# Unread products in three TensorE waits at the head of layer 1, and zero-padded weights for the compressed keys and values

## The chip, the cores and the metric

The kernel runs on one core of a Trainium2 chip. The metric is the device time of one execution, in microseconds (us). The core has four computing engines, each with its own queue: TensorE (PE; its weight loads are listed apart as PEld), VectorE (DVE), ScalarE (ACT) and GpSimd (POOL); SyncE (SP) issues transfers. They wait for each other through semaphores only.

## What is computed

Two layers over x of shape [4, 512, 128], all in float32. Each layer is `x + attention(xn) + ffn(xn)`, with xn the layer norm of x. Layer 0 has attention with silu weights over 8 heads and a feed-forward part with four-bit blocks. Layer 1, cut to what matters here:

```python
nq  = _rms(x @ w_cq, g_qnorm)            # 96 columns
ckv = _rms(x @ w_ckv, g_kvnorm)          # 32 columns
q_nope, q_rope = nq @ w_dq_nope, rope(nq @ w_dq_rope)     # 16 heads of 32 and 64
k_nope, v1 = ckv @ w_dk_nope, ckv @ w_dv                  # 16 heads of 32 each
k_rope = rope(x @ w_krope) / 16
scores = x @ w_imp;  idx = sort(top_k(scores, 32));  sel = x[idx]
ks, vs = rope(sel @ w_selk), sel @ w_selv
kw, vw = rope(x @ w_wink), x @ w_winv
out = g0 * attn(q, k1, v1, causal) + g1 * attn(q, ks, vs) + g2 * attn(q, kw, vw, causal)
return out @ w_proj
```

After it come eight experts (top 2 by a router), and the sum goes to the output.

## The kernel before

One batch (512 tokens, four tiles of 128) is one turn of a loop on each engine; there are four turns. A turn has layer 0, then the head of layer 1, then four groups of four heads with five windows each, then the experts. The order in each queue is written out by hand: the strings `ORDER`, `EXTRA`, `START` and `END` give, engine by engine, the operations by short names, and `fills` (L1239 on) issues the one that is named on PE. Every filling of a PSUM bank first waits until the bank's filling four places earlier has been read; the four banks 4 to 7 go round in this way. A product of float32 operands stands in the trace as two PE records, so an x2 there is one product.

The head of layer 1 on PE (L1452 to L1469) goes as follows. PE waits for `w_in`, `pool_init` and the normed rows `xn` (DVE). XNT transposes xn, ACT copies it to `xnT`. Four products with `wcat` (CAT; compressed queries, compressed keys and values, router) follow into banks 0 and 1; then KA and KB (window keys, weights `wwink`), the importance row with `wimp_row` into bank 2, the gate logits into bank 3 (L1464), then KRA, KRB (`wkr`), KN3 and V3 (`wwinv`). ACT and DVE form from CAT the scaled rows `cn` (DVE L955, L956). CT transposes cn once `cn_ready` has come, ACT copies it to `cT`: rows 0 to 95 of cT are nq, rows 96 to 127 are ckv. From cT come QA, QB, QN (96 rows, weights in `wqk`), KN1 (32 rows, L1281) and V1 (32 rows, four products, one for each tile of tokens, L1284). After CT's rows DVE works on the choice of the 32 tokens (L964 to L979) and only then turns the first queries (L786 to L793); V1 takes the bank of QA, so it waits for DVE L790. RANK (two small products) and the scores of the first window, S(0,0), follow; S(0,0) also waits for L793.

DVE's queue in the head: the mean of xnT, the copies of KA and KB, the largest gate logit (L945, which ends in `gmax_ready`), the copy of KRA (L719), the root-mean-square chain (L950 on), cn, the choice, the turned queries. POOL turns KA and KB (L545 to L552) and then KRA and KRB while DVE is at this chain.

`wqk` is one tile of 128 rows: rows 0 to 95 hold the weights of the queries, rows 96 to 127 those of KN1 (`wk_nope`) and V1 (`wv_all`), so that these share their rows with ckv in cT.

Of the kernel before, what the change touches and what calls it, by code (L numbers as in the profile page):

```python
# [20 lines left out]
P = 128  # L21
# [22 lines left out]
H1, NOPE, ROPE, VH = 16, 32, 64, 32  # L44
QK = NOPE + ROPE
QL, KVL, KEEP = 96, 32, 32
# [107 lines left out]
OPS = {engine: operations(engine) for engine in ORDER}  # L154
# [34 lines left out]
def program(nc, t):  # L189

    with ExitStack() as ctx:
        def sb(name, shape, dt=F32):
            return ctx.enter_context(nc.sbuf_tensor(name, shape, dt))
# [4 lines left out]
        bank = [ctx.enter_context(nc.psum_tensor(f"bank{i}", [P, 512], F32)) for i in range(8)]  # L198
# [22 lines left out]
        ident = cst[:, C_ID:C_ID + P]  # L221
# [5 lines left out]
        cosT = sb("cosT", [P, S])  # L227
# [14 lines left out]
        wqk = sb("wqk", [P, H1 * QK])  # L242
        wq_rope = wqk[0:QL, 0:H1 * ROPE].rearrange("p (x h n) -> p x h n", x=2, h=H1)
        wq_nope = wqk[0:QL, H1 * ROPE:].rearrange("p (h n) -> p h n", h=H1)
        wk_nope = wqk[QL:P, 0:H1 * NOPE].rearrange("p (h n) -> p h n", h=H1)
        wv_all = wqk[QL:P, H1 * NOPE:H1 * 2 * NOPE].rearrange("p (h n) -> p h n", h=H1)
        wkr = sb("wkr", [P, 2, GH, ROPE // 2])
        wselk = sb("wselk", [P, 3, H1, 32])
        wselv = sb("wselv", [P, H1 * VH])
# [46 lines left out]
        cT = sb("cT", [P, S])  # L296
# [73 lines left out]
        def bc(ap, shape):  # L370
            return ap.broadcast_to(shape)
# [13 lines left out]
        def read(key, b):  # L385
            engine, n = READ[key]
            return s["ring_" + engine], (FIRST if engine == "act" else 0) + b * READS[engine] + n
# [26 lines left out]
        def values_out(key):  # L414
# [4 lines left out]
            if len(WINDOWS[u]) == 1:  # L419
# [15 lines left out]
                  (wwinv[:, :, :], t["L1_attn_w_winv"].rearrange("k (h n) -> k h n", h=H1)),  # L435
                  *((wq_rope[:, x], t["L1_attn_w_dq_rope"].rearrange("k (h x n) -> k x h n", h=H1, x=2)[:, x]) for x in range(2)),
                  (wqk[0:QL, H1 * ROPE:], t["L1_attn_w_dq_nope"]),
                  (wqk[QL:P, 0:H1 * NOPE], t["L1_attn_w_dk_nope"]),
                  (wqk[QL:P, H1 * NOPE:H1 * 2 * NOPE], t["L1_attn_w_dv"]),
                  *((wselk[:, x], t["L1_attn_w_selk"].rearrange("k (h x n) -> k x h n", h=H1, x=3)[:, x]) for x in (A_, B_, N_)),  # L440
                  (wselv[:, :], t["L1_attn_w_selv"]),
                  (wproj[:, :, :], t["L1_attn_w_proj"].rearrange("(g k) n -> k g n", k=P))]
# [45 lines left out]
        def _(pool):  # L488
            for n in STARTED:
                pool.sem_inc(s[n], FIRST)  # L490
            for n in ("eg_ready", "fuse_ready"):
# [6 lines left out]
            pool.wait_ge(s["pool_init"], 4)  # L498
            pool.affine_select(out=earlier[:, :, :], in_=earlier[:, :, :], compare_op=ALU.is_gt, fill=0.0, base=0,
                               pattern=[[P, TT], [-1, S]], channel_multiplier=1).then_inc(s["pool_init"], 1)  # L500

            pool.wait_ge(s["rope_in"], 32)
            for f in range(2):
# [711 lines left out]
        def _(pe):  # L1215
            def mm(out, l, r, start=True, stop=True):
                return pe.matmul(out, l, r, start=start, stop=stop, skip_group_check=True)  # L1217
# [24 lines left out]
            def fills(key, b):  # L1242
# [35 lines left out]
                elif kind in ("KRA", "KRB"):  # L1278
                    ins = mm(ps[:, :], flat(wkr[:, "AB".index(kind[2])]), xnT[:, :])
                elif kind == "KN1":  # L1280
                    ins = mm(ps[:, :], flat(wk_nope[:, heads, :]), cT[QL:P, :])  # L1281
                elif kind == "V1":
                    for tt in range(TT):
                        ins = mm(ps[:, tile(tt)], cT[QL:P, tile(tt)], flat(wv_all[:, heads, :]))  # L1284
                elif kind == "V3":
                    for tt in range(TT):
                        ins = mm(ps[:, tile(tt)], xnT[:, tile(tt)], flat(wwinv[:, heads, :]))
# [50 lines left out]
            def scores(g, u, b):  # L1338

                pe.wait_ge(*exps(b, g, u))  # L1340
                if u == 0:
                    if g == 0:
                        pe.wait_ge(s["q_turned"], b + 1)
                        pe.wait_ge(s["pre_done"], b + 1)
                        pe.wait_ge(s["srow_copied"], b + 1)
                    pe.wait_ge(*turned(("ropeK", g) if g == 0 else max([("ropeK", g), ("ropeQ", g)], key=ROPES.index), b))
                    for w in reads([("QN", g), ("KN3", g)], b):
                        pe.wait_ge(*w)
                if u == 2:
                    if g == 0:  # L1350
                        pe.wait_ge(*turned(("ropeR", 0), b))
                    pe.wait_ge(*read(("KN1", g), b))
                for x in (N_, A_, B_):
                    for a, q, c0, w in WINDOWS[u]:
                        for r in range(GH):
                            rows = slice(32 * r, 32 * r + 32)
                            keys = (k1 if a == 0 else kw)(g, x)
                            mm(bank[r][:, c0:c0 + w], q1(g, x)[rows, q * P:(q + 1) * P], keys[rows, 0:w], x == N_ and c0 == 0, False)
                tiles = [(c0 + w) // P - 1 for _, _, c0, w in WINDOWS[u]]
                for r in range(GH):  # L1360
                    out = b4[r][:, tiles[0]:tiles[-1] + 1:max(tiles[-1] - tiles[0], 1), :]
                    mm(out, ident_b[:, :], bc(mask_b[:, :].rearrange("p (a n) -> p a n", a=1), [P, len(tiles), P]), False, True).then_inc(s["s_ready"], 1)

            pe.wait_ge(s["xq_ready"], 1)
            for tt in range(TT):
# [3 lines left out]
            with pe.Fori(0, B) as b:  # L1369
# [80 lines left out]
                ins.then_inc(s["down_done"], 1)  # L1450

                pe.wait_ge(s["w_in"], LOADED)  # L1452
                pe.wait_ge(s["pool_init"], 5)
                fills(("XNT", 0), b)
                pe.wait_ge(*read(("XNT", 0), b))
                for tt in range(TT):
# [5 lines left out]
                mm(bank[2][:, :], wimp_row[:, :], xnT[:, :]).then_inc(s["srow_ready"], 1)  # L1462
                pe.wait_ge(s["mean_ready"], b + 1)
                mm(bank[3][:, 0:3], mean_rep[:, :], wgate[:, :]).then_inc(s["gl_ready"], 1)  # L1464
                for key in OPS["pe"]["start"][3:8]:
                    fills(key, b)
                pe.wait_ge(*read(("CT", 0), b))
                for key in OPS["pe"]["start"][8:]:
                    fills(key, b)  # L1469
                for g in range(NG):  # L1470
                    for u in range(NW):
# [98 lines left out]
```

## Time and profile before

| | us |
|---|---|
| median of 3 runs | 1253.39 |
| lowest, highest | 1250.27, 1256.86 |
| the profiled execution | 1254.82 |
| its span, first to last instruction | 1253.1 |

Over the span PE is busy 88%, DVE 66%, ACT 48% and POOL 29% of the time. The granted clock of TensorE has two levels, 2.4 GHz (1.00 in the rows) and 1.2 GHz (0.50); its mean over the span is 0.94. A slice of the page is 31.3 us long; the four heads of layer 1 begin at about 66, 372, 676 and 980 us.

### The profile page before, as it was taken

What the parts mean: (1) busy time and instruction counts of PE and PEld (TensorE: products, weight loads), DVE (VectorE), ACT (ScalarE), POOL (GpSimd) and SP (SyncE); (2) the same over time, 40 slices, a digit from 0 to 9 for tenths busy, and PEclk for the clock granted to TensorE, in tenths of its full rate; (3) what the DMA queues carried; (4) which work ended last, traced back from release to release, by engine and by line L of the source; (5) the groups of instructions that cost most, each with busy time, mean ns of one, the idle gap of its engine ahead of it and who ended that gap; (6) DMA issues with size and microseconds to landing.
All of it is one profiled execution on the core that took longest, in us unless ns stands there. A gap on an engine that the chain in (4) does not pass through costs nothing.

```text
span 1253.1 us, 29470 instructions
## 1 busy us (share of the span) xinstructions
PE 1098.7 (88%) x10317; PEld 735.0 (59%) x10317; DVE 830.4 (66%) x1974; ACT 602.3 (48%) x1700; POOL 364.6 (29%) x289
## 2 busy tenths in 40 slices
PE   2768999989966999999977799998997689999898
PEld 2435666765633567666554366776664347667655
DVE  6775657665677576676666757657677666676657
ACT  2523655553352455556235256556425435556542
POOL 2453253200035614510003463250003334514000
PEclk7878999999986999999998799999998879999999
DMA  8600000001200000000110000000021000000002
GB/s 132 129 1 10 2 2 2 2 2 40 73 1 0 10 2 2 2 2 6 56 53 2 9 2 2 2 2 2 10 68 37 1 9 2 2 2 2 2 25 61
DMA packets 45307, 24.02 MB, mean 19 GB/s; under 512 B 20704, under 2 KB 43560, under 8 KB 45136
## 3 DMA queue, kind: packets, MB, share of 16 engines
q1 hardware_dynamic: 40880, 20.31, 7.1%
q8 instruction: 90, 1.47, 0.5%
q10 hardware_dynamic: 4272, 1.70, 0.5%
q14 instruction: 65, 0.53, 0.2%
HBM read 20.93 MB, written 1.40 MB: 18 GB/s over the span
## 4 chain that ended last, share of the span: by engine, by line
PE 51%; issue 31%; DVE 12%; POOL 2%; DMA 2%; ACT 1%; DVEq 0%; SPq 0%; POOLq 0%; ACTq 0%
PE bank L1217 39%; PE bank L1264 9%; DVE probT L708 2%; DVE arena L910 2%; DMA bias<-ext_dram 1%; PE bank L1327 1%; DVE nmax L778 1%; POOL qy L567 1%; POOL og L558 1%; POOL og L560 1%; DVE og L734 0%; DVE rs L624 0%; PE bank L1321 0%; DVE rs L623 0%; DVE p L964 0%
## 5 line engine op out<-in xcount | busy, mean ns | idle before, releaser
L1098 ACT ACTIVATE prob<-bank,nmax 128x128 f32<-128x128 f32 (+3 forms) x512 | 263.2, 528 | 103.4 <-DVE nmax L778 63.8
L1217 PE MATMUL bank<-arena 32*128 32x384 f32 (+3 forms) x3328 | 267.5, 459 | 27.9 <-DVE arena L910 25.4
L778 DVE TENSOR_REDUCE nmax<-bank 128x1 f32<-128x128 f32 (+2 forms) x384 | 172.2, 505 | 130.3 <-PE bank L1217 130.0
L1217 PEld LDWEIGHTS bank<-arena 32*128 32x128 f32 x3328 | 153.3, 191 | 114.7 <-issue 45.4
L1264 PE MATMUL bank<-cst,prob 128*128 128x128 f32 x1280 | 175.7, 278 | 15.0 <-ACT prob L1098 10.2
L1054 ACT ACTIVATE probT<-bank 128x512 f32<-128x512 f32 x176 | 101.8, 599 | 149.0 <-PE bank L1264 149.0
L1264 PEld LDWEIGHTS bank<-cst,prob 128*128 128x128 f32 x1280 | 142.9, 142 | 46.2 <-ACT prob L1098 32.6
L558 POOL TENSOR_TENSOR og<-og 128x512 f32<-128x512 f32 x16 | 20.3, 1268 | 432.9 <-DVE og L734 279.0
L1217 PE MATMUL bank<-xnT,wexp 128*128 128x512 f32 x256 | 115.2, 592 | 0.0
L708 DVE COPY probT<-bank 128x512 f32<-128x512 f32 x144 | 95.8, 684 | 18.0 <-PE bank L1264 18.0
L1098 ACT ACTIVATION_READ_ACCUMULATOR prob<-bank,nmax 128x1 f32 x512 | 105.4, 206 | 0.0
L1217 PE MATMUL bank<-probT,arena 128*32 128x128 f32 x2560 | 87.7, 278 | 12.7 <-DVE probT L708 12.7
L1199 ACT ACTIVATE arena<-bank 128x512 f32<-128x512 f32 x64 | 37.8, 597 | 125.4 <-PE bank L1217 125.3
L775 DVE TENSOR_REDUCE nmax<-bank 128x2 f32<-128x512 f32 x64 | 42.1, 684 | 69.6 <-PE bank L1217 69.6
L1217 PEld LDWEIGHTS bank<-probT,arena 128*32 128x32 f32 x2560 | 65.7, 110 | 35.8 <-issue 17.5
L1217 PE MATMUL bank<-cT,wqk 96*128 96x512 f32 (+1 forms) x128 | 80.6, 738 | 3.1 <-ACT cT L1082 3.1
L545 POOL TENSOR_TENSOR arena<-arena,cosT 128x512 f32<-128x512 f32 x32 | 40.6, 1269 | 135.5 <-DVE arena L717 119.1
L1217 PEld LDWEIGHTS bank<-xnT,wexp 128*128 128x128 f32 x256 | 46.5, 190 | 47.8 <-issue 46.9
L997 DVE TENSOR_TENSOR arena<-arena,bank 128x512 f32<-128x512 f32 x64 | 42.9, 687 | 42.0 <-ACT arena L1199 38.9
L1217 PEld LDWEIGHTS bank<-wexp,arena 128*128 128x128 f32 x512 | 61.2, 192 | 14.5 <-issue 14.5
L1217 PE MATMUL bank<-wexp,arena 128*128 128x128 f32 x512 | 62.6, 275 | 4.2 <-DVE x L736 4.2
L567 POOL TENSOR_TENSOR qy<-hq,qs 128x1408 f32<-128x1408 f32 x4 | 10.4, 2590 | 169.1 <-DVE pause L900 169.1
(270 smaller groups left out, 1718.7 us busy)
## 6 DMA issues: line engine op xcount, KB each, us to landing
wexp<-L_ffn_kernel_gating_EDF SPq DMA_DIRECT2D x32, 128.0 KB, 2.3
wexp<-L_ffn_kernel_up_EDF SPq DMA_DIRECT2D x32, 128.0 KB, 2.2
wexp<-L_ffn_kernel_down_EFD SPq DMA_DIRECT2D x32, 128.0 KB, 2.2
bias<-ext_dram SPq DMA_DIRECT2D x8, 256.0 KB, 10.8
xs<-x_next ACTq DMA_DIRECT2D x4, 256.0 KB, 2.7
out<-x SPq DMA_DIRECT2D x4, 256.0 KB, 3.8
wwink<-L_attn_w_wink SPq DMA_DIRECT2D x3, 256.0 KB, 4.7
wselk<-L_attn_w_selk SPq DMA_DIRECT2D x3, 256.0 KB, 4.6
```

The lines of the kernel that those rows point to most:

```text
L545: pool.tensor_tensor(by[0], half[0], cos, ALU.mult)
L558: pool.tensor_tensor(og[:, 0], og[:, 0], og[:, 1], ALU.add).then_inc(s["pool_step"], 1)
L708: ins = dve.tensor_copy(probT[:, int(kind[1]), :], ps)
L775: ins = dve.tensor_reduce(nmax[:, r, :], bank[r][:, :].rearrange("p (k n) -> p k n", k=2), AX_X, ALU.max, negate=True)
L778: ins = dve.tensor_reduce(nmax[:, r, k:k + 1], bank[r][:, c0:c0 + w], AX_X, ALU.max, negate=True)
L910: ins = dve.tensor_tensor(sbias[:, n % 3, c0:c0 + w], bank[RING[n % len(RING)]][:, c0:c0 + w], bias[:, h, 0:w], ALU.add)
L997: dve.tensor_tensor(fuse[:, j, f, :], esg[:, f, :], bank[2 + f][:, :], ALU.mult).then_inc(s["fuse_ready"], 1)
L1054: ins = act.activation(probT[:, int(kind[1]), :], ps, ACT.Copy)
L1098: ins = act.activation(prob[:, r, c0:c0 + w], bank[r][:, c0:c0 + w], ACT.Exp, bias=nmax[:, r, k:k + 1], accum_out=sums[:, g % 2, a, q, r:r ...
L1199: act.activation(esg[:, f, :], bank[f][:, :], ACT.Silu).then_inc(s["esg_done"], 1)
L1217: return pe.matmul(out, l, r, start=start, stop=stop, skip_group_check=True)
L1264: ins = pe.transpose(ps[:, tile(k)], prob[:, r, tile(k)], ident)
```

## The change

Three places in PE's queue get products whose result nobody reads: the identity as weights, `cosT` (128 x 512) as the other operand, written whole into a bank. Five stand ahead of XNT (bank 7), five between V3 and CT (bank 3, behind a wait for `gmax_ready`, after which nobody reads the gate logits there any more), three between KN1 and V1 (bank 3).

The weights of KN1 and V1 move out of wqk to a tile of their own, `wkv`, of 128 rows. Rows 96 to 127 hold them; rows 0 to 95 are set to zero by one new memset on POOL in the setup. KN1 and V1 then run over all 128 rows of cT, in all four groups; the zeros cancel the rows of nq. The waits for `pool_init` on PE go from 5 to 6.

```diff
+        wkv = sb("wkv", [P, 2, H1, NOPE])
+        wk_nope, wv_all = wkv[:, 0], wkv[:, 1]
-        wk_nope = wqk[QL:P, 0:H1 * NOPE].rearrange("p (h n) -> p h n", h=H1)
-        wv_all = wqk[QL:P, H1 * NOPE:H1 * 2 * NOPE].rearrange("p (h n) -> p h n", h=H1)
...
-                  (wqk[QL:P, 0:H1 * NOPE], t["L1_attn_w_dk_nope"]),
-                  (wqk[QL:P, H1 * NOPE:H1 * 2 * NOPE], t["L1_attn_w_dv"]),
+                  (wk_nope[QL:P], t["L1_attn_w_dk_nope"].rearrange("k (h n) -> k h n", h=H1)),
+                  (wv_all[QL:P], t["L1_attn_w_dv"].rearrange("k (h n) -> k h n", h=H1)),
...
+            pool.memset(wkv[0:QL, :, :, :], 0.0).then_inc(s["pool_init"], 1)
...
-                    ins = mm(ps[:, :], flat(wk_nope[:, heads, :]), cT[QL:P, :])
+                    ins = mm(ps[:, :], flat(wk_nope[:, heads, :]), cT[:, :])
...
-                        ins = mm(ps[:, tile(tt)], cT[QL:P, tile(tt)], flat(wv_all[:, heads, :]))
+                        ins = mm(ps[:, tile(tt)], cT[:, tile(tt)], flat(wv_all[:, heads, :]))
...
+            def keep_busy(n, times):
+                for _ in range(times):
+                    mm(bank[n][:, :], ident, cosT[:, :])
...
-                pe.wait_ge(s["pool_init"], 5)
+                pe.wait_ge(s["pool_init"], 6)
+                keep_busy(7, 5)
                 fills(("XNT", 0), b)
...
-                for key in OPS["pe"]["start"][3:8]:
+                for key in OPS["pe"]["start"][3:7]:
                     fills(key, b)
+                pe.wait_ge(s["gmax_ready"], b + 1)
+                keep_busy(3, 5)
+                fills(("CT", 0), b)
                 pe.wait_ge(*read(("CT", 0), b))
-                for key in OPS["pe"]["start"][8:]:
+                for key in OPS["pe"]["start"][8:12]:
+                    fills(key, b)
+                keep_busy(3, 3)
+                for key in OPS["pe"]["start"][12:]:
                     fills(key, b)
```

The first place, PE's queue at the end of layer 0 and the start of the head, before. `wd_T` is the down projection of layer 0, L1291 is XNT, `wcat` is CAT, `wwink` x2 is KA and KB.

```order
L1445 MATMUL bank<-cst,xqT 128x128 x4
L1217 MATMUL bank<-wd_T,arena 128x128 x6
L1289 ISA
L1291 MATMUL bank<-cst,xn 128x128 x4
L1455 REGISTER_ALU
L1217 MATMUL bank<-wcat,xnT 128x136 x4
L1217 MATMUL bank<-xnT,wwink 128x512 x2
```

The same place now:

```order
L1453 MATMUL bank<-cst,xqT 128x128 x4
L1219 MATMUL bank<-wd_T,arena 128x128 x6
L1219 MATMUL bank<-cosT,cst 128x512 x5
L1291 ISA
L1293 MATMUL bank<-cst,xn 128x128 x4
L1464 REGISTER_ALU
L1219 MATMUL bank<-wcat,xnT 128x136 x4
L1219 MATMUL bank<-xnT,wwink 128x512 x2
```

The five products stand ahead of XNT and of its wait for xn; the rest keeps its order.

The second place, PE's queue from V3 (`wwinv`) over CT (L1295, now L1297) to QA, before:

```order
L1217 MATMUL bank<-wwinv,xnT 128x128 x4
L1256 REGISTER_ALU
L1295 MATMUL bank<-cst,cn 128x128 x4
L1467 REGISTER_ALU
L1256 REGISTER_ALU
L1217 MATMUL bank<-cT,wqk 128x512
```

The same place now:

```order
L1219 MATMUL bank<-wwinv,xnT 128x128 x4
L1219 MATMUL bank<-cosT,cst 128x512 x5
L1258 REGISTER_ALU
L1297 MATMUL bank<-cst,cn 128x128 x4
L1479 REGISTER_ALU
L1258 REGISTER_ALU
L1219 MATMUL bank<-cT,wqk 128x512
```

Five products stand between V3 and CT, ahead of CT's wait for cn.

The third place, from the end of the queries' products to RANK, before. The `cT,wqk` row is QN and KN1, `wqk,cT` is V1, `issel` and `selbefore` are RANK.

```order
L1217 MATMUL bank<-cT,wqk 128x512 x2
L1256 REGISTER_ALU
L1217 MATMUL bank<-wqk,cT 128x128 x4
L1217 MATMUL bank<-issel,cst 128x4
L1217 MATMUL bank<-selbefore,ones 128x4
```

The same place now:

```order
L1219 MATMUL bank<-cT,wqk 128x512
L1219 MATMUL bank<-cT,wkv 128x512
L1219 MATMUL bank<-cosT,cst 128x512 x3
L1258 REGISTER_ALU
L1219 MATMUL bank<-wkv,cT 128x128 x4
L1219 MATMUL bank<-issel,cst 128x4
L1219 MATMUL bank<-selbefore,ones 128x4
```

KN1 and V1 read `wkv`, and three products stand between them, ahead of V1's wait for the turned queries.

## Rows read from the trace of the kernel before

**Rows 1.** The page: granted TensorE clock in 40 slices (tenths of full), chain shares by engine.
```profile
PEclk7878999999986999999998799999998879999999
...
PE 51%; issue 31%; DVE 12%; POOL 2%; DMA 2%; ACT 1%; DVEq 0%; SPq 0%; POOLq 0%; ACTq 0%
```

**Rows 2.** Timeline of PE, batch 0: start us, length us, what, [idle before <-what ended it].
```profile
70.75 1.11 PE L1291 MATMUL bank<-cst,xn 128*128 128x128 f32 x4 [4.97 <-DVE xn L643]
72.55 2.18 PE L1217 MATMUL bank<-wcat,xnT 128*128 128x136 f32 x8 [0.69 <-ACT xnT L1080]
74.53 2.35 PE L1217 MATMUL bank<-xnT,wwink 128*128 128x512 f32 x4
...
77.71 1.96 PE L1217 MATMUL bank<-xnT,wkr 128*128 128x512 f32 x4
...
80.37 1.05 PE L1217 MATMUL bank<-wwinv,xnT 128*128 128x128 f32 x8
...
87.66 6.29 PE L1217 MATMUL bank<-cT,wqk 96*128 96x512 f32 x8 [0.76 <-ACT cT L1082]
97.60 2.07 PE L1217 MATMUL bank<-wqk,cT 32*128 32x128 f32 x8 [3.65 <-DVE arena L790]
...
105.98 0.47 PE L1217 MATMUL bank<-mask_b,ident_b 128*128 128x128 bf16 x4
```

**Rows 3.** Timeline of PE, batch 1, the same columns.
```profile
380.49 2.96 PE L1217 MATMUL bank<-xnT,wwink 128*128 128x512 f32 x4
...
384.29 1.96 PE L1217 MATMUL bank<-xnT,wkr 128*128 128x512 f32 x4
...
392.39 0.64 PE L1295 MATMUL bank<-cst,cn 128*128 128x128 f32 x4 [4.39 <-DVE cn L956]
393.79 7.48 PE L1217 MATMUL bank<-cT,wqk 96*128 96x512 f32 x8 [0.76 <-ACT cT L1082]
404.18 2.07 PE L1217 MATMUL bank<-wqk,cT 32*128 32x128 f32 x8 [2.91 <-DVE arena L790]
...
411.30 0.40 PE L1217 MATMUL bank<-mask_b,ident_b 128*128 128x128 bf16 x4
```

**Rows 4.** Stretches: A:B length, PE busy (records), granted clock, DMA share, GB/s.
```profile
65.80:68.60 2.80, 0.00 (x0) 1.00 0.00 0
68.70:75.40 6.70, 3.96 (x14) 0.50 0.00 1
75.50:85.60 10.10, 5.92 (x22) 1.00 0.00 0
85.80:92.40 6.60, 5.83 (x10) 0.50 0.01 1
96.00:106.10 10.10, 8.50 (x38) 0.50 0.09 26
375.90:382.60 6.70, 5.20 (x15) 0.50 0.01 1
404.20:409.90 5.70, 5.70 (x28) 0.50 0.15 46
708.00:713.70 5.70, 5.70 (x28) 0.50 0.16 46
1011.90:1020.80 8.90, 8.90 (x42) 0.50 0.10 29
```

**Rows 5.** Timeline of DVE, batch 0.
```profile
78.85 0.69 DVE L719 TENSOR_SCALAR arena<-bank 128x512 f32<-128x512 f32 x1 [0.55 <-PE bank L1217]
```

**Rows 6.** Timeline of POOL in the setup.
```profile
2.57 0.95 POOL L495 MEMSET v0z<- 128x1024 f32 x1
...
7.41 1.94 POOL L505 COPY arena<-arena 128x128 f32<-128x128 f32 x8
```

**Rows 7.** Timeline of the weight loads around KN1, QB, KN3 of group 1, batch 0.
```profile
125.19 0.30 PEld L1217 LDWEIGHTS bank<-cT,wqk 96*128 96x128 f32 x2 [0.76 <-issue]
125.72 0.19 PEld L1217 LDWEIGHTS bank<-xnT,wwink 128*128 128x128 f32 x1 [0.24 <-issue]
```

## The prediction

> **What bounds the kernel now.** I read the page first, then PE's timeline at the heads of layer 1, then the granted clock in stretches, then DVE beside PE. The page [rows 1] says that the chain which ended last lies on PE for 51% of the span, and that the clock is below its full level in the slices where a head of layer 1 lies (and in the first ones). The reader should see the same pattern in the timeline of every batch [rows 2, 3]: PE stands idle three times, each time for DVE. In batch 0 it waits 4.97 us for xn ahead of XNT, in batch 1 (the other heads read alike) 4.39 us for cn ahead of CT, and 2.91 us (3.65 in batch 0) for the turned queries ahead of V1. The stretches [rows 4] show what the clock does with that. In the first 2.8 us of the first wait it is still 1.00; from 68.7 to 75.4 it is 0.50, so XNT, CAT and part of KA run at 1.2 GHz. From 75.5 to 85.6 it is 1.00, through the second wait, and falls as that ends: 85.8 to 92.4 is at 0.50, all of it CT and query products. It is at 0.50 again from 96.0 to 106.1, that is through V1, RANK and S(0,0).
>
> Which of these low stretches lies on the path? The first does. After XNT, PE runs without a break to KRA, and DVE waits for KRA (0.55 us idle, released by PE, at 78.85 [rows 5]); everything up to cn hangs on that copy. KRA starts at 384.29 and CT at 392.39 [rows 3], 8.10 us that belong to DVE and ACT. The second does not: after cn DVE does the choice of the tokens, and V1 starts 11.79 us after CT in batch 1 (392.39 to 404.18) because DVE gets to L790 only then; QA and QB, which DVE needs, are done half way through that time even at 0.50. The third does: V1, RANK and S(0,0) are PE's own, and DVE waits for the scores.
>
> **The first wait.** Five products are 10 records. One product of 512 columns takes 0.87 us at full clock (KRA, KRB and KN3 take 80.37 - 77.71 = 2.66 us [rows 2]), so the five take 4.35 us and end 0.6 us before xn is there. They begin right behind layer 0's last product, with the clock at 1.00 [rows 4], and leave idle pieces of 0.6 and 0.7 us only. So I take it that XNT, CAT and KA run at full clock. What that is worth:
> XNT: 1.11 us at 0.50; four transposes at 1.00 take 0.64 (CT, batch 1 [rows 3]): 0.47.
> CAT: 2.18 us for eight records; V3, eight records of nearly the same size, takes 1.05 at 1.00 [rows 2]: 1.1.
> KA to KRA: three products and the gate logits at full clock, 3 x 0.87 + 0.14 = 2.75 us. In batch 0 it takes 77.71 - 74.53 = 3.18, in batch 1 384.29 - 380.49 = 3.80: 0.43 and 1.05. Batches 2 and 3 read like batch 1.
> Sum: 2.0 in batch 0 and 2.6 in each of the three others, **9.8 us**. It comes through if nobody else is late at KRA: DVE's earlier inputs (KA, KB, the logits) come from the same run of PE and move with it, and so does CAT, behind which ACT has its squares.
>
> **The second wait.** The fill has 4.35 us of work in 4.39 us. V3's last record is counted to its modelled end, though the next product can start before that, so some 0.2 us are left. A wait for gmax_ready is new; behind it on PE are the fill and CT, and DVE has finished L946 before KRA's copy, long before V3 ends, so it costs nothing. CT, QA, QB, QN and KN1 then run at 1.00: the eight records take 3.5 us and not 7.48 [rows 3]. On the path that is **0**, since V1 is released by DVE. Were the fill late by some tenths, it would cost nothing either, as QA and QB have several us to spare before DVE wants them.
>
> **The third wait.** QA starts 1.4 us after CT, KN1 ends 3.5 later, the fill of three adds 2.6: 7.5 us. V1's release stays at 11.79. So PE is idle for 4.3 us, longer than before (2.91 and 3.65), when the slow products filled more of it. The first wait of 4.97 us let the clock fall [rows 4], the second of 4.39 did so as it ended, and the present third ones of 2.91 and 3.65 run into a low clock too. So I don't count on 1.00 at V1. What is left is when it rises again. V1 is issued at 404.18 and the stretch to 409.9 is at 0.50 in batch 1, the same in batch 2 (708.0 to 713.7); in batches 0 and 3 it lasts to 106.1 and 1020.8, some 8.6 us after V1 [rows 4]: a mean of 7.2 us. What did PE do in that time? V1 uses 32 of 128 rows. For full rows the nearest case is batch 0's head: CAT starts at 72.55 and the clock is up by 75.5, 2.9 us later; in batch 1 CAT starts 2.0 us ahead of KA, at 378.5, and the clock is up after 382.6, 4.1 us later; with 96 rows QA's group starts at 87.66 and the clock is up after 92.4, 4.9 us. With all rows active in V1, but RANK's tiny products between, I take 5.2 us, 2.0 earlier than now. Each us of earlier rise is worth 0.45: V1 to the mask takes 105.98 - 97.60 = 8.38 us where it rose at 8.6, and 411.30 - 404.18 = 7.12 where it rose at 5.8 [rows 2, 3], 1.26 us for 2.8. So 0.9, say 1.0 us in a head, **4.0 us** in four. Bounds: 0 (the rise comes as before), and on the other side a clock that never falls: 8.38 and 7.12 would become about 4.2 (half of 8.38), which gives 2 x 4.2 + 2 x 2.9 = 14.2 us.
>
> **The padding elsewhere.** KN1 and V1 also run for groups 1 to 3 of each batch, 12 times each, between other products. Neither the number of records nor their columns change. In the row of weight loads [rows 7] the load for QB begins at 125.19, when KN1's stream is over, with 0.11 us of PE's time before QB's second half, while the load for KN3 (128 rows behind 96) is hidden. So a change of rows seems to cost 0.1 us here, and all-row products may save it or move it: -0.1 to +0.1 for each of 24 KN1 and V1 in the later groups, -2.4 to +2.4 us, and I take 0, as the change from or to 96 rows remains beside it.
> The Trainium skill, page "TensorE: Matmul & The Clock Gate", Part 3, says that a weight load overlaps a running matmul only where the two use different row groups. By that rule padding is a loss, since KN1's rows 96 to 127 and QB's rows 0 to 95 are disjoint and their loads would be hidden now. The rows show the reverse for this very pair; by the rule the sum would be 2.4 us worse at most.
>
> **Setup.** The memset has 1024 columns like that of v0z, 0.95 us [rows 6]. Behind it in POOL's queue are the rope copies (7.41 to 9.35), which would end at 10.3; PE transposes them behind xn's transposes, after 12 us in the trace, and the masks of the bias wait for transfers until 32 us. Cost 0. Without that cover it would be 1 us once.
>
> **The sum.** 1254.8 (the profiled execution, 1.4 above the median) - 9.8 - 0 - 4.0 = 1241.0 us. I do not take the 1.4 off again: when the clock falls and rises differs from batch to batch, so the two numbers differ by that chance.
>
> **The rivals.**
> (a) *Only the first wait gives.* The rise in the third comes no sooner, since the idle time before V1 is longer than now. 1254.8 - 9.8 = 1245.0.
> (b) *The clock holds through the third wait too.* For it: 2.8 us of idling were at 1.00 in the first wait, and 4 us in the second. Against it: 2.91 us in batch 1 ended low, though that wait began low. 1254.8 - 9.8 - 14.2 = 1230.8.
> (c) *The fills themselves become the wait.* If the clock is at 0.50 when a fill begins, five products take 8.7 us where 4.39 are idle. In the second wait CT is 4.3 us late, then 1.8 to QA, 6.9 for the queries and KN1 (eight records of 0.86), 5.2 for the third fill: V1 could start 18.2 us after cn and not 11.8, 6.4 us late in each head, +25.6. Less the first wait's gain that is 1270.6. It decides on the clock at the start of a fill; the stretches show 1.00 at the two places where five are put, in all that I read, so this is unlikely.
> (d) *The gain is lost on the way,* because POOL's turning of KA and KB, which shares the time with DVE's short steps, falls differently on them, or a later stretch of low clock (the slices show others) comes at a worse place. The head's 9.8 then shrinks to some 3: 1251.
>
> **How the numbers follow.** My forecast, first wait in full and a part of the third, has 0.62: 1241.0, with its own bounds 1237 to 1244. (a) 0.15, (b) 0.08, (c) 0.04, (d) 0.11. The range is 1232 to 1248: it holds the forecast and (a) with the spread of the padding and of the runs, and most of the way to (b). A measurement of this kernel can tell about 0.5% (6.3 us) from no change. Faster by more than that is below 1247.1: the forecast, (a), (b) and a little of (d), 0.86. Within it: most of (d), 0.09. Slower: (c) and a remainder, 0.05.
>
> **What would show it.** Right: XNT about 0.64 us and CAT about 1.1 in all four batches, KA to KRA about 2.75; 10 filling records ending just before XNT and before CT; CT at 8.1 us after KRA and V1 11.8 us after CT, as now; the low stretch at V1 ending some 5 us after V1 starts. Wrong: a fill at 0.85 us a record, CT starting later than 8.2 us after KRA, V1 later than 11.8 after CT, or V1 at 1.05 us, which would be (b).

## The result, and the profile after

| | before | changed |
|---|---|---|
| median of 20 runs each, us | 1250.88 | 1246.92 |
| lowest to highest, us | 1248.94 to 1256.86 | 1240.82 to 1250.66 |
| ratio of the two, with its interval | | 0.9961 (0.9946 to 0.9975) |
| the profiled execution, us | 1254.82 | 1249.13 |
| its span, mean granted clock | 1253.1, 0.940 | 1247.3, 0.958 |

The change is faster by 0.4%, some 5 us (3 to 7). The forecast was 13.8 us less against the profiled execution; the two profiled executions lie 5.7 us apart. The profiled execution before lies 3.9 us above its median, that of the change 2.2 us above. The 20 executions of the change differ from each other: the fastest, 1240.82 us, had a mean granted clock of 0.971, the profiled one 0.958. So the rows below tell of one execution that was low for longer than most.

Timeline of PE, batch 0 of the changed kernel, the columns as in [rows 2]:

```profile
65.72 4.46 PE L1219 MATMUL bank<-cosT,cst 128*128 128x512 f32 x10
70.86 0.66 PE L1293 MATMUL bank<-cst,xn 128*128 128x128 f32 x4 [0.68 <-DVE xn L645]
72.20 1.19 PE L1219 MATMUL bank<-wcat,xnT 128*128 128x136 f32 x8 [0.69 <-ACT xnT L1082]
73.23 1.88 PE L1219 MATMUL bank<-xnT,wwink 128*128 128x512 f32 x4
...
75.94 1.96 PE L1219 MATMUL bank<-xnT,wkr 128*128 128x512 f32 x4
...
79.49 4.46 PE L1219 MATMUL bank<-cosT,cst 128*128 128x512 f32 x10
84.06 0.63 PE L1297 MATMUL bank<-cst,cn 128*128 128x128 f32 x4
85.45 2.84 PE L1219 MATMUL bank<-cT,wqk 96*128 96x512 f32 x6 [0.76 <-ACT cT L1084]
88.12 1.02 PE L1219 MATMUL bank<-cT,wkv 128*128 128x512 f32 x2
88.98 2.74 PE L1219 MATMUL bank<-cosT,cst 128*128 128x512 f32 x6
95.85 2.08 PE L1219 MATMUL bank<-wkv,cT 128*128 128x128 f32 x8 [4.13 <-DVE arena L792]
...
103.94 0.44 PE L1219 MATMUL bank<-mask_b,ident_b 128*128 128x128 bf16 x4
```

Up to V1 it reads as forecast: XNT 0.66 and CAT 1.19 us (1.11 and 2.18 in [rows 2]), KRA 5.08 us after XNT where it was 6.96 (7.57, 7.57 and 7.51 in the other batches), CT 8.1 us after KRA, V1 11.8 us after CT. V1 itself takes 2.08 us as before, and V1 to the mask 8.09 us. Stretches of the changed kernel, columns as in [rows 4]:

```profile
66.00:93.00 27.00, 23.48 (x72) 1.00 0.00 1
94.00:104.00 10.00, 8.15 (x37) 0.50 0.10 28
...
346.50:356.60 10.10, 7.16 (x40) 0.50 0.01 2
397.70:407.80 10.10, 8.42 (x40) 0.50 0.10 28
558.10:561.40 3.30, 3.30 (x32) 0.50 0.00 0
```

The two low stretches of the head's first part are gone, from 66 to 93 us the clock is 1.00. The third is there, in all four heads of this execution, and lasts until 8.2 to 8.7 us after V1's start. The low stretch in layer 0 (346.5 to 356.6) is longer than in the trace before (10.2 us, where it was 6.8), and one near 558 us, at the end of the attention of batch 1, is new.

To compare kernels I use four numbers of each batch, all differences of starts in PE's timeline. "The mask" is the product with `mask_b` that ends the scores S(0,0); S(0,1), the scores of the second window, to the first expert product is called the attention below. The rows for batches 0, 1, 2, 3:

| | XNT to KRA | V1 to the mask of S(0,0) | S(0,1) to the first expert product | CAT to CAT of the next batch |
|---|---|---|---|---|
| before | 6.96, 7.57, 7.57, 7.51 | 8.38, 7.11, 7.11, 8.38 | 175.7, 174.1, 174.1, 175.7 | 305.96, 303.79, 303.90 |
| changed | 5.09 in all | 8.09 in all | 175.28 in all | 303.53, 303.58, 303.76 |

Head, first part: 1.87 + 2.48 + 2.48 + 2.42 = 9.3 us less. V1 to the mask: 0.3 less twice, 1.0 more twice, 1.4 us more in all. Attention: 0.4 less twice, 1.2 more twice, 1.4 more. The rest is layer 0, 0.1 to 0.2 more in batches 1 to 3, and the start. That makes the 5.8 us between the spans. A whole batch, CAT to CAT, is as long as before but for the first.

### The profile page after: what moved, and what is told of

It reads as the page before. It is cut to its first block, busy times and chain, and to the rows that moved or that the text cites. A ratio compares the mean times of both kernels' runs of the same rounds, so it can differ in the third digit from the quotient of the medians.

```text
span 1247.3 us, 29679 instructions
## 1 busy us (share of the span) xinstructions
PE 1120.5 (90%) x10421; PEld 747.0 (60%) x10421; DVE 830.7 (67%) x1974; ACT 602.4 (48%) x1700; POOL 365.6 (29%) x290
## 4 chain that ended last, share of the span: by engine, by line
PE 49%; issue 32%; DVE 12%; POOL 2%; DMA 2%; ACT 1%; DVEq 1%; SPq 0%; POOLq 0%; ACTq 0%
PE bank L1219 38%; PE bank L1266 9%; DVE probT L710 2%; DVE arena L912 2%; DMA bias<-ext_dram 1%; PE bank L1329 1%; DVE nmax L780 1%; POOL qy L569 1%; POOL og L560 1%; POOL og L562 1%; DVE x L738 0%; DVE og L736 0%; DVE rs L626 0%; DVE rs L625 0%; PE bank L1323 0%
## 5 line engine op out<-in xcount | busy, mean ns | idle before, releaser
L1219 PE MATMUL bank<-arena 32*128 32x384 f32 (+3 forms) x3328 | 274.6, 468 | 25.7 <-DVE arena L912 23.3
L1219 PEld LDWEIGHTS bank<-arena 32*128 32x128 f32 x3328 | 155.8, 195 | 115.0 <-issue 47.6
L569 POOL TENSOR_TENSOR qy<-hq,qs 128x1408 f32<-128x1408 f32 x4 | 10.4, 2588 | 169.3 <-DVE pause L902 169.3
L912 DVE TENSOR_TENSOR arena<-bank,bias 128x512 f32<-128x512 f32 (+3 forms) x128 | 53.1, 481 | 5.7 <-PE bank L1219 4.6
```

Source lines behind the costliest of these rows:

```text
L912: ins = dve.tensor_tensor(sbias[:, n % 3, c0:c0 + w], bank[RING[n % len(RING)]][:, c0:c0 + w], bias[:, h, 0:w], ALU.add)
```

## The experiments

My first theory was the prediction's: the gain is that of the first wait, padding is free. The rivals were that the padding or the other fills carry the gain, and that a late or slow fill becomes the wait.

All ratios below are to the kernel before, run beside each; its own median was between 1250.9 and 1253.8 us from one set of runs to the next, so a difference of 2 to 3 us between medians of different sets says nothing. The row numbers come from one profiled execution of each kernel. The table of all stands at the end of this section.

**The first fill alone**, the 32-row weights as before.

```diff
                 pe.wait_ge(s["w_in"], LOADED)
                 pe.wait_ge(s["pool_init"], 5)
+                keep_busy(7, 5)
                 fills(("XNT", 0), b)
```

> The kernel before plus only the five unread products ahead of XNT. My theory: the whole gain of the change comes from here. XNT, CAT and KA run at full clock, V1 starts some 2.2 us sooner after the end of layer 0 in each head, so 8 to 10 us less than before unless the clock gives some back later (in layer 0 and where the attention passes to the experts). Rival (the padding or the other fills are needed for the gain): under 3 us less than before. Here the clock should fall again in the second wait and CT and the queries run at 0.50, which costs nothing, since V1 is released by DVE.

Measured: ratio 0.9991 (0.9978 to 1.0005), no difference that can be told. The theory's mechanism is there: 5.09 us from XNT to KRA in all batches, 9.3 us less. The theory's time is not, and the rival's number is met without its reason. The rows show who has it. PE of this kernel at the end of batch 1's attention:

```profile
558.18 0.75 PE L1264 MATMUL bank<-cst,prob 128*128 128x128 f32 x4 [2.08 <-ACT prob L1098]
558.87 1.94 PE L1217 MATMUL bank<-probT,arena 128*32 128x128 f32 x32
```

and the same place in the kernel before, 2.8 us later in time:

```profile
561.00 0.66 PE L1264 MATMUL bank<-cst,prob 128*128 128x128 f32 x4 [2.07 <-ACT prob L1098]
561.59 1.08 PE L1217 MATMUL bank<-probT,arena 128*32 128x128 f32 x32
```

The same 32 records take 1.94 and not 1.08 us: a low stretch (558.7 to 561.9) lies on them now. It comes in all four batches and did in two before, 1.5 us each. V1 to the mask is 8.34 to 8.38 in all four, 1.25 us more in two of them. That makes 3.1 us (attention) and 2.5 us (V1 to the mask). And from the first expert product of batch 2 to XNT of batch 3 it takes 93.4 us and not 90.8: PE stands idle for 2.75 us where the loop turns (1.98 before), then the clock falls and is low longer in layer 0. Sum: 3.1 + 2.5 + 2.7 = 8.3 us given back in places that the edit doesn't touch.

**The first and the second fill**, no third, no padding.

> Fills ahead of XNT and ahead of CT, no third fill, weights as before (32 rows). Theory: the same time as with the first fill alone, within 2 us, since what the second fill speeds up (CT, QA, QB, QN, KN1) is not on the path; 10 records of fill between V3 and CT, CT still 8.1 us after KRA. Rival: the second fill costs (CT late) or helps the third wait by keeping the clock; then the two differ by over 3 us.

Measured: 0.9979 (0.9966 to 0.9992). Within 2 us of the one fill, as expected; CT follows KRA by 8.11 us, so the second fill is not late. V1 to the mask is 8.3 us.

**Seven products in the third wait** instead of three.

```diff
-                keep_busy(3, 3)
+                keep_busy(3, 7)
```

> The changed kernel with seven products instead of three in the third wait. KN1 ends about 4.9 us after CT, seven products take 6.0 us, V1 is released at 11.8 us, so that 0.9 us of idling is left instead of 4.1. Theory (the three products are too few to hold the clock, and V1, RANK and S(0,0) run at 0.50 for all of their 8.1 us): V1 takes 1.05 us, and V1 to the mask about 4.2 us, some 3.9 us less in each head, 15 us less than the changed kernel, about 1232. Rival (32-row scores let the clock fall by themselves, or DVE is the bound behind V1): V1 to the mask stays above 7 us and the time is within 4 us of the changed kernel.

Measured: 1231.43 us, 0.983 (0.9812 to 0.9849), as the theory had it. PE, batch 0, and the stretch of the whole head:

```profile
95.72 1.16 PE L1219 MATMUL bank<-wkv,cT 128*128 128x128 f32 x8 [0.71 <-DVE arena L792]
...
97.28 2.86 PE L1219 MATMUL bank<-arena 32*128 32x512 f32 x24
100.07 0.40 PE L1219 MATMUL bank<-mask_b,ident_b 128*128 128x128 bf16 x4
```

```profile
66.00:110.00 44.00, 40.34 (x211) 1.00 0.02 7
```

V1 to the mask is 4.35 us in all batches, against 8.09, which is 15 us in four. Nothing was late behind V1 on DVE: from the mask to S(0,1) it is 4.4 us in both kernels.

**Padding alone**, no fill.

> The kernel before with padded weights alone (wkv, all rows of cT in KN1 and V1), no fills. Theory: no gain and no cost, within 3 us of before; V1 itself takes as long as before (2.07 us at 0.50), and the clock after it rises no sooner than 5.8 to 8.6 us after V1 starts. Rival one (my prediction): the rise comes about 5.2 us after V1 starts, 3 to 5 us less. Rival two (all-row products lose the overlap of weight loads with 96-row products): 2 us more.

Measured: 0.9992 (0.9977 to 1.0007). V1 to the mask is 7.14, 7.21, 6.98 and 7.16 us. That is less than the mean of 7.75 before, by 0.6 us a head and not by the 0.9 to 1.0 that I had put on it, and the total doesn't show it: XNT to KRA took 7.56 to 8.03 us in this trace where it was 6.96 to 7.57, 1.8 us more in the four heads. The rival that is my prediction falls. PE, batch 1, and two stretches:

```profile
403.31 2.08 PE L1219 MATMUL bank<-wkv,cT 128*128 128x128 f32 x8 [3.53 <-DVE arena L792]
```

```profile
402.80:409.50 6.70, 6.19 (x28) 0.50 0.14 42
409.70:413.00 3.30, 2.74 (x32) 1.00 0.00 0
```

The clock rises 5.8 to 6.3 us after V1's start in the four heads, not at 5.2, and 5.8 is what batches 1 and 2 had before with 32 rows. S(0,1) to the experts is 173.7 or 175.2 us where the unpadded kernels have 174.1 or 175.7: the padding takes 0.4 us off a batch there, which I had bounded and taken at zero.

**The change without its padding.**

> The changed kernel (fills of five, five and three) with the weights as before (32 rows, in wqk). Theory: V1 with full rows does not bring the rise sooner (V1 to the mask 8.1 us in the changed kernel, 8.3 to 8.4 here), and between S(0,1) and the experts the padding takes 0.4 us off each batch (175.28 against 175.67 to 175.71 in the kernels without it). So 2 to 3 us more than the changed kernel. Rival (the padding is what makes the rise come): 5 us more or over, V1 to the mask in some heads well over 8.4.

Measured: 1241.61 us, 0.991 (0.9882 to 0.9938), so it is faster than the change and not slower. Both the theory and its rival are wrong. PE, batch 1:

```profile
394.15 2.84 PE L1217 MATMUL bank<-cosT,cst 128*128 128x512 f32 x6
400.75 1.15 PE L1217 MATMUL bank<-wqk,cT 32*128 32x128 f32 x8 [3.75 <-DVE arena L790]
...
406.79 0.40 PE L1217 MATMUL bank<-mask_b,ident_b 128*128 128x128 bf16 x4
```

```profile
377.00:402.00 25.00, 20.29 (x68) 1.00 0.00 0
402.30:405.50 3.20, 3.20 (x18) 0.50 0.29 82
```

Here the clock bore the same idling of 3.75 us, V1 ran in 1.15, and the low stretch came after it and was short: 6.05 us from V1 to the mask in three heads. In the changed kernel the clock fell 2.1 us after the fill's end (91.7 to 93.8), here 5.2 us after it (397.0 to 402.2), when V1 had been running since 400.75. In batch 0 of this same kernel it fell 2.5 us after the fill (92.5 to 95.0), and V1 to the mask is 8.39 us. Batches 1 and 2 came out at 300.33 and 300.28 us.

**Seven products, no padding.**

> Fills of five, five and seven, weights as before. Theory: once the third fill leaves under 1 us of idling, the clock holds at V1 whatever its rows, so V1 to the mask is 4.35 us as with the padding, and the time is that of the padded one plus the 0.4 us a batch, about 1233. Rival: 32-row products after the fill let the clock fall inside V1 or S(0,0), then V1 to the mask is over 5 us and the time 1238 or more.

Measured: 1234.64 us, 0.9856 (0.9834 to 0.9877), V1 to the mask 4.41 us in all four. The padding isn't needed for the clock once the wait is full.

**What a known piece of work costs.** In groups 1 to 3, KN3 is issued twice:

```diff
+                    if kind == "KN3" and g > 0:
+                        mm(ps[:, :], flat(wwink[:, 0, heads, :]), xnT[:, :])
                     ins = mm(ps[:, :], flat(wwink[:, "NAB".index(kind[1]), heads, :]), xnT[:, :])
```

> The kernel with fills of five, five and seven, and in groups 1 to 3 of every batch KN3 issued twice (the result is the same): 12 more products of 0.87 us on PE in a stretch of full clock. It gives the price of a known piece of work where few low stretches remain. Theory (low stretches give part of any shift back, and here few are left): the cost comes through in full, 6 to 10 us. Rival (PE has slack there): under 4 us.

> The same 12 repeated KN3 products on the kernel before. Theory (in a batch with many low stretches, whose ends do not move with the work, a shift is partly taken up by them, in both directions; this is what took the 9 us of the first fill): the cost is under half of what it is on the kernel with the long third fill, or differs from it by over 4 us. Rival (each piece of work on PE's path costs its own length in both): the same cost as there, within 2 us.

Measured: 1243.6 us (12.2 more than that kernel without them) and 1265.31 (13.5 more than the kernel before). The first is more than the 6 to 10 us that I had expected. Twelve products of 0.87 us are 10.4 us, 2.6 a batch. S(0,1) to the experts grows by that where no low stretch differs (173.7 to 176.3, and 174.1 to 176.7 us), but by 1.0 us in the batches in which the repeated products rid the attention of its low stretch: 7.2 and 8.6 us in four batches. Both pay the 10.4 and more in total, so my theory of damping in this form falls and its rival stands, within 2 us. What I had not foreseen is the batch length: with the products the kernel before goes from 303.79 and 303.90 to 307.25 and 307.09 us, that is by 3.3 where 2.6 were added. On the kernel with seven fills two turns of the loop are longer too, with 3.19 and 2.77 us of idling on PE (1.44 to 1.58 without the products).

**One such product on the first-fill kernel**, group 1 only.

> The kernel with the first fill alone, and KN3 of group 1 issued twice: one more product of 0.87 us a batch on PE at full clock. On the kernel before three such products a batch cost 13.5 us in four batches where their own length is 10.4, and the first fill, which takes 2.4 us out of each head, gave 1 us in all. Theory (the length of a whole batch comes out near a few values, 300.3, 303.8 and 307.1 us from XNT to XNT, and a small change of work is taken up by the low stretches until it passes to the next value): the extra product costs under 1.5 us, or over 6. Rival (it costs its own length): 3.5 us, between 2 and 5.

Measured: 1249.3 us, 0.9985 (0.9964 to 1.0007), against 0.9991 without the product. The work of 3.5 us costs nothing that can be seen. It is in the rows, and so is what pays for it: the attention takes 174.99 us in all batches, 0.9 more than the 174.1 of a batch without its low stretch, and less than the 175.7 with it. Batches: 303.53, 303.55, 306.72 us, against 304.20, 303.87, 306.83 without it.

**The same product with and without padding.** Whether the padding costs 5 us of its own was still open.

> The changed kernel with KN3 of group 1 issued twice, one more product of 0.87 us a batch. Theory (the length of a batch is taken up by its low stretches): the time changes by under 1.5 us, or goes the other way. Rival (its own length): 3.5 us more than the changed kernel, ratio to before 0.999.

> The same added product on the changed kernel without padding (ratio to before 0.991 without it). Theory: a batch passes from 300.3 us to 303.8, 8 us or more in all, or stays where it is, under 1.5 us; the gap to the padded one is not the same as without the product. Rival (padding has a cost of its own of 5 us): 3.5 us more, and again 5 us ahead of the padded kernel with the same product.

Measured: padded 0.9947 (0.9925 to 0.9969) where it was 0.9961, unpadded 0.9978 (0.9955 to 1.0001) where it was 0.991. One and the same product costs nothing in one kernel and, by the ratios, 8.5 us in the other (6.9 by the medians), and the padded one is no longer the slower of the two; whether it is now the faster the intervals don't tell. V1 to the mask is now 8.09, 5.88, 6.98, 6.98 with the padding and 6.05, 7.38, 8.38, 7.39 without. So the padding has no cost of its own of that size; where the low stretches fall decides. But batches of 306.1 and 304.9 us are not the 303.8 that I had named.

**No second fill**, seven products in the third wait.

> Fills of five, none and seven, with the padding. Theory (a fill that begins at the low clock becomes the wait itself; my rival (c)): the clock falls at the end of the second wait, CT, the queries and KN1 take 8.7 us and not 4.9, and the seven products up to 12 us where 3 are left; V1 starts well over 13 us after CT and not at 11.8, 15 to 35 us more in all than the kernel with all three fills, if the clock stays low; about 6 us if it rises while the fill runs. Rival (the second fill is of no use): within 3 us of 1231.4.

Measured: 1240.6 us, 0.9908 (0.9879 to 0.9937), 9 us behind the kernel with all three. PE, batch 1:

```profile
384.04 1.09 PE L1297 MATMUL bank<-cst,cn 128*128 128x128 f32 x4 [4.39 <-DVE cn L958]
385.89 5.24 PE L1219 MATMUL bank<-cT,wqk 96*128 96x512 f32 x6 [0.76 <-ACT cT L1084]
...
391.83 6.17 PE L1219 MATMUL bank<-cosT,cst 128*128 128x512 f32 x14
397.84 1.05 PE L1219 MATMUL bank<-wkv,cT 128*128 128x128 f32 x8
```

V1 follows CT by 13.6 to 13.9 us and not 11.8, with no idling before it: the fill is the wait. In this batch the clock is low from 383.9 to 390.8 and was back when the fill began, so it cost 2 us a head and not the 6 or more that I had put on a fill at 0.50. That is the prediction's rival (c) at its mildest, and it is what the second fill is for.

**Five products in the third wait.**

> The changed kernel with five products in the third wait instead of three or seven; 2.4 us of idling are left ahead of V1 (4.1 with three, 0.7 with seven). Theory (it is the idling ahead of V1 that lets the clock fall): V1 to the mask near 4.35 us in most heads, the time within 3 us of that with seven (1231.4, ratio 0.983). Rival: the fall comes with any gap of that size, V1 to the mask over 6 us in most heads, ratio 0.99 or above.

Measured: 1238.63 us, 0.9896 (0.9868 to 0.9924). V1 to the mask 6.08, 5.92, 4.35, 5.97: V1 itself runs at full clock in all four (1.16 us), but in three of them the clock falls 1.3 to 2.1 us after V1's start. Neither reading was right in full; the time is half way between.

**Two and three products in the waits of layer 0**, with seven in the third wait.

```diff
                 for u in range(1, UNITS):
+                    if u <= 2:
+                        keep_busy(3, 3)
                     scores0(u)
```

> Fills of five, five and seven with the padding, and three unread products each ahead of the second and third set of layer 0's scores (bank 3, 2.6 us where PE waits 2.85 and 2.8 us for DVE). Theory: the low stretches that are left in layer 0 (6.8 to 10.2 us a batch from the end of the projections) go, and with them what PE loses there (V times weights at 1.94 us for eight records against 1.06): 1 to 2 us a batch, 1224 to 1229, and the runs lie close together. Rival (layer 0 is bound by DVE and ACT there, so that a faster PE only waits longer): within 3 us of 1231.4, the time of the same kernel without these fills.

> Seven products in the third wait, and two instead of three unread products in each of the two waits of layer 0. With three each, layer 0 took 36.12 us against 35.2 to 35.4 without, as the scores came late behind the fill, and no time was gained though the mean clock rose to 0.996. Theory (layer 0 is bound by DVE and ACT, so that nothing is to be had there, and the loss was the fill's lateness): layer 0 at 35.2 us, total within 2 us of 1231.4, ratio 0.983. Rival (the higher clock is worth something once the fill isn't late): 3 us less or more, ratio under 0.981.

Measured: 1232.82 us (0.9846) and 1232.66 us (0.9843), mean clock 0.996 and 0.994. No gain with either. With two the fill isn't late, and layer 0, from its first product to the end of its last, takes 36.1 us all the same, so my reason for it (a late fill) was wrong. Stretches of the kernel with three, where the loop turns:

```profile
326.00:330.00 4.00, 0.81 (x8) 1.00 0.25 72
330.30:333.50 3.20, 3.20 (x6) 0.50 0.63 171
333.70:345.00 11.30, 11.22 (x57) 1.00 0.07 22
```

and layer 0's first product, without these fills and with them:

```profile
329.98 1.45 PE L1219 MATMUL bank<-wgu_T,xqT 128*128 128x352 f32 x4 [1.55 <-issue]
```

```profile
329.89 2.44 PE L1219 MATMUL bank<-wgu_T,xqT 128*128 128x352 f32 x4 [3.19 <-issue]
```

A low stretch that the kernel without these fills doesn't have lies on the first products of layer 0 at every turn, and CAT to CAT is 300.50, 300.15, 300.55 us. Ahead of it, with the clock still at 1.00, PE is idle for 2.85 to 3.26 us and not 1.44 to 1.58. So the longer idling comes first, and the low clock behind it. What holds PE there the profile doesn't show (`issue`); with two products each it is the same, 2.76 to 2.94 us.

**Two more products where the loop turns**, without and with layer 0's two.

```diff
                 down(E - 1, 1)
+                keep_busy(3, 2)
```

> Fills of five, five and seven with the padding, and two unread products behind the last expert's, ahead of the loop's turn, where PE is idle for 1.4 to 3.2 us. Theory: in this kernel the clock does not fall there, so nothing is won, within 2 us of 1231.4; if the two products come in the way of the next batch, up to 1.7 us a batch more, 1238.

> The same with two products in each of layer 0's two waits. Theory (the low stretch behind the turn takes back what the fills in layer 0 give): with it gone hardly a low stretch is left, batches of 297 to 298.5 us and not 300.3, and 1222 to 1227 in all. Rival (layer 0's fills give nothing by themselves): 1230 or more, though the clock stays up.

Measured: 1232.82 us (0.9834, 0.9805 to 0.9863) and 1232.45 us (0.983, 0.98 to 0.9861). In the second, layer 0 is at 34.4 us in batches 1 to 3, 0.8 to 0.9 less than in the kernel with seven products alone, and the low stretch behind the turn is gone. But the turn itself is later (the first product of layer 0 comes 51.4 to 51.8 us after the first expert product in two of three batches, 50.1 to 50.2 with no fill there), and three batches of four have the low stretch at the end of the attention, 1.5 us each. The theory's 1222 to 1227 was wrong.

All of them, with the ratio to the kernel before:

| fills (XNT, CT, V1), rows of V1 | median, us | ratio | CAT to CAT |
|---|---|---|---|
| 5, 0, 0; 32 | 1252.33 | 0.9991 | 304.20, 303.87, 306.83 |
| the same and one product | 1249.3 | 0.9985 | 303.53, 303.55, 306.72 |
| 5, 5, 0; 32 | 1251.53 | 0.9979 | 303.85, 303.80, 307.03 |
| 0, 0, 0; 128 | 1251.7 | 0.9992 | 303.53, 308.15, 303.02 |
| 5, 5, 3; 128 (the change) | 1246.92 | 0.9961 | 303.53, 303.58, 303.76 |
| the same and one product | 1245.39 | 0.9947 | 303.97, 302.66, 303.80 |
| 5, 5, 3; 32 | 1241.61 | 0.9910 | 304.52, 300.33, 300.28 |
| the same and one product | 1248.48 | 0.9978 | 300.63, 306.09, 304.92 |
| 5, 5, 5; 128 | 1238.63 | 0.9896 | 301.09, 302.69, 297.97 |
| 5, 0, 7; 128 | 1240.6 | 0.9908 | 300.00, 299.77, 303.75 |
| 5, 5, 7; 128 | 1231.43 | 0.983 | 299.60, 297.71, 299.63 |
| the same and three products | 1243.6 | 0.9932 | 303.85, 303.57, 300.54 |
| 5, 5, 7; 32 | 1234.64 | 0.9856 | 298.14, 300.26, 300.36 |
| 5, 5, 7; 128, layer 0 three, two | 1232.82, 1232.66 | 0.9846, 0.9843 | 300.50, 300.15, 300.55 with three |
| 5, 5, 7; 128, loop's turn, with layer 0 | 1232.82, 1232.45 | 0.9834, 0.983 | 297.86, 299.96, 300.04 without |
| 0, 0, 0; 32 and three products | 1265.31 | 1.0104 | 308.36, 307.25, 307.09 |

Of the 57 batch lengths in all these traces 37 lie within 0.4 us of 300.3, 303.8 or 307.1, in kernels whose work on PE differs by more than that. The best version, which beats both kernels, is the change with seven products in the third wait; the four with further fills are no faster.

## Why the prediction was wrong

- *The first wait, 9.8 us.* Right in mechanism and size as far as the head goes: 9.3 us less from XNT to KRA. XNT 0.66 (0.64 forecast), CAT 1.19 (1.1), the fill 4.46 us (4.35; 2.66 us for three products is 0.89 each and not 0.87) with 0.68 left ahead of XNT.
- *"It comes through".* This failed. I had checked who might be late at KRA, and nobody was. With the first fill alone 8.3 of 9.3 us are given back: at V1, and 180 to 280 us further on, in stretches at 0.50 at the end of the attention and in layer 0, and in a longer turn of the loop. In the change it is 1.4 us in the attention and a few tenths in layer 0. My rival (d) named a later stretch of low clock as one of its two causes, with a chance of 0.11 for both, and gave no reason why a shorter head should bring one; nothing points to its other cause, POOL's turning of KA and KB.
- *The second wait, 0.* Right: CT 8.11 us after KRA, and the fill beginning 4.6 us before CT leaves 0.1. It isn't useless, though: without it the queries run at 0.50, and a long third fill becomes the wait.
- *The third wait, 4.0 us less.* This is the term that missed most. V1 to the mask came out at 8.09 us in all four heads, 1.4 us more in all than before, 5.4 us from the forecast. The step that failed is that rows set to work in V1 would bring the rise sooner, 5.2 us after V1; I had it from three nearest rows, all of dense products. In the change the rise came after 8.2 to 8.7. The runs show no effect of the rows on the rise that could be told: in the heads in which V1 began at 0.50, the rise came 5.8 to 6.3 us after it or 8.2 to 8.7 with the padding (the change, the padding alone, the change with one more product), and 5.8 to 6.3 or 8.1 to 9.1 without. In the padded ones it was early where the clock had fallen 0.6 to 1.0 us ahead of V1, and late where it had fallen 1.5 to 2.0 us ahead. What sets the moment of the fall is open: with one more product on the change both kinds came behind the same 4.15 us of idling. That RANK's 0.9 us, in which PE does next to nothing, keeps the clock down is argued only: no kernel is without it. The four heads of one execution are not independent: in most kernels they come out alike, or three of them do.
- *That the clock would not hold with three products.* Right: 4.13 us of idling, and V1 at 2.08 us. The unpadded kernel shows that nearly the same gap, 3.75 us, can be followed by a V1 at full clock (1.15 us at 400.75). The kernel padded and with one more product shows it for 4.14 us, in one head.
- *The padding elsewhere, 0.* It was 0.4 us a batch less. The Trainium skill, page "TensorE: Matmul & The Clock Gate", Part 3, has weight loads overlap only between different row groups, by which padding would have cost; the attention part of every padded kernel is 0.4 us shorter, as the load rows in [rows 7] had hinted.
- *Setup, 0.* The first XNT came at 70.86 us, against 70.75; other kernels, padded or not, have it between 70.1 and 71.9.

That 1246.92 us lies inside 1232 to 1248 is luck. The sum started from an execution 3.9 us above the median of the 20; counted from the median the range would have been 1228 to 1244, and of the change of 13.8 us about a third came.

The sum, from these: forecast -13.8; measured between the spans of the profiled executions -5.8, of which -9.3 is the first wait, +1.4 the third, +1.4 the attention, +0.7 the start and layer 0.

What is shown: that time is given back in untouched places, most of it in low stretches (rows of the first-fill kernel), that one product more costs nothing in one kernel and 8.5 us in another, and that the padding isn't the cause of the 5 us between the padded and the unpadded change. What is only argued: why batch lengths gather at a few values. The reading that I hold is that the clock's falls and rises come at times that the work doesn't set, so that a batch that would be a little shorter or longer meets them at other places and is pulled back to nearly the same length. For it: in the change the heads of all four batches are alike to 0.02 us up to V1, and yet the clock falls 2.0, 1.8, 1.6 and 1.5 us ahead of V1 and rises 8.2, 8.5, 8.7 and 8.7 us after it. The low stretches themselves come in few lengths, in these traces mostly 3.4, 6.8 or 10.2 us, and the three common batch lengths lie 3.5 and 3.3 us apart. The kernel before with three more products (303.8 to 307.2) and with the first fill (303.8 still) fit it too; the lengths of 302.7 and 304.9 don't fit well. No kernel here proves it. A second part has nothing to do with the clock at first: without a fill there PE is idle at the loop's turn for 1.4 to 2.1 us in most turns and for 2.75 to 3.3 us in others, and each of the longer ones has a low stretch behind it, so that such a turn costs 2 to 3.3 us. The two kernels with hardly a low stretch and batches of 300 (three and two fills in layer 0) have the long idling at all their turns. Why the turn has two lengths is open.

## What to carry to other kernels

Here unread products paid in full only with every wait of the head filled to under 1 us: in the third wait three products of seven gave 0.4% with the padding and 0.9% without, five 1.0%, all seven 1.7%. The first wait filled alone gave 0.1%, and padding to all rows was no substitute. Fill in order, since a fill that starts behind work at the low clock is itself late. In a loop whose turns are nearly alike, judge a gain of under 1% by the whole batch length and by a second variant with a known small product added: if that costs nothing or far too much, the first number was in part luck of where the low stretches fell. Take the number from many executions: a profiled one is only one of them.

## What the runs showed that I had not expected

- The clock fell 2.1 us after the fill's last product in one kernel (91.7 to 93.8, the change) and 5.2 us after it in another (397.0 to 402.2, without padding), when V1 had been running for 1.4 us, for nearly the same idling.
- The spread of the runs is wide in some kernels: 9.8 us from lowest to highest of 20 runs for the change, 7.9 for the kernel before, 3.5 of five with seven products, whose head is at 1.00 throughout. It doesn't simply follow the clock: six runs of the kernel before with three more products, at 0.944, lie within 4.6 us.
- The granted clock can go from 0.977 to 0.996 (seven products, then with layer 0's three) without any time won; the turn of the loop took longer there.
